# Field attention with a dense tower: the square stored in partition order, and a new order of work in the tail

## The edit

The square's store writes partition p to row p of its DRAM block, and the loads find row 4q+g at 32g+q, in place of a store that puts the rows in order. In the tail the maximum and the exponential read the scores out of PSUM. The tail's y matmuls are issued before the output layer of the first 384 rows, and the first-layer half that needs only the features comes after that layer. The second layer of the last 128 rows has the rows as the stationary operand and the weights as the moving one, with the bias added by a matmul of ones; one VectorE operation then does relu, the product with w3 and the sum. Two of the four first-layer relus of these rows go to VectorE, and the output is stored in two parts. ScalarE's copies of gathered fields into `emb` walk fields innermost in place of rows.

```diff
+TAIL_BANK = 3
+LAST_BANKS = (6, 7, 0, 1)
+OUT_BANK = 2
...
             def store_square(u):
 
                 t, first, n = min(u, TILES - 1), (0 if u == 0 else FIELDS), (LOWER * LOWER if u == 0 else SQUARE - FIELDS)
-                dst = AP(tensor=square_dram, offset=t * TILE * SQUARE + first,
-                         ap=[[SQUARE, QUAD], [QUAD * SQUARE, 32], [1, n]])
+                dst = AP(tensor=square_dram, offset=t * TILE * SQUARE + first, ap=[[SQUARE, TILE], [1, n]])
                 sp.wait_ge(s_square, u + 1)
                 sp.dma_start(dst, square0 if u == 0 else square[:, FIELDS:SQUARE]).then_inc(s_square_out, 16)
...
             def stacked_square(row, n):
+
                 first, lane = (0, LOWER) if row < TILE else (FIELDS, FIELDS)
-                return AP(tensor=square_dram, offset=row * SQUARE + first,
-                          ap=[[lane, LOWER], [STACK * SQUARE, n], [1, LOWER]])
+                at = row // TILE * TILE + 32 * (row % QUAD) + row % TILE // QUAD
+                return AP(tensor=square_dram, offset=at * SQUARE + first,
+                          ap=[[lane, LOWER], [SQUARE, n], [1, LOWER]])
...
             store_square(TILES - 1)
+            sp.wait_ge(s_exp, TILES)
+            sp.dma_start(w3_row, AP(tensor=w3.tensor, offset=0, ap=[[0, 128], [1, HID2]])).then_inc(s_rowload, 16)
+            sp.dma_start(b2_row, b2.rearrange("(o n) -> o n", o=1)).then_inc(s_rowload, 16)
             for j in range(CUT_EVENTS):
                 y_loads(TILES - 1, j)
...
-            sp.wait_ge(s_mlpact, 14)
-            sp.dma_start(out.rearrange("b o -> o b"), y_sb).then_inc(s_out, 16)
-            sp.wait_ge(s_out, 16)
+            sp.wait_ge(s_mlpact, 7)
+            sp.dma_start(out[0:EARLY, :].rearrange("b o -> o b"), y_sb).then_inc(s_out, 16)
+            sp.wait_ge(s_last, 1)
+            sp.dma_start(out[EARLY:BATCH, :], y_last[:, :]).then_inc(s_out, 16)
+            sp.wait_ge(s_out, 32)
...
             def softmax_max(u):
-                dve.wait_ge(s_sc_out, u + 1)
-                nc.vector.tensor_reduce(neg_max[:, :], scores[:, :], axis=AX, op=ALU.max,
-                                        negate=True).then_inc(s_max, 1)
+                if u < TILES:
+                    dve.wait_ge(s_sc_out, u + 1)
+                    nc.vector.tensor_reduce(neg_max[:, :], scores[:, :], axis=AX, op=ALU.max,
+                                            negate=True).then_inc(s_max, 1)
+                else:
+                    dve.wait_ge(s_scores, ALL // 2)
+                    nc.vector.tensor_reduce(neg_max[:, :], pp[:, SCX:SCX + 2, 0:PAIRS // 2], axis=mybir.AxisListType.XY,
+                                            op=ALU.max, negate=True).then_inc(s_max, 1)
...
+            for m in (1, 3):
+                dve.wait_ge(s_mlp, 8 + m)
+                nc.vector.tensor_scalar(h1[:, m * BATCH + EARLY:(m + 1) * BATCH], pp[:, LAST_BANKS[m], 0:TILE],
+                                        b1_sb[:, m:m + 1], 0.0, ALU.add, ALU.max).then_inc(s_mlpvec, 1)
+            dve.wait_ge(s_rowload, 32)
+            dve.wait_ge(s_mlp, 12)
+            nc.vector.scalar_tensor_tensor(out=weighted, in0=pp[:, OUT_BANK, 0:HID2], scalar=0.0, in1=w3_row,
+                                           op0=ALU.max, op1=ALU.mult, accum_out=y_last[:, :]).then_inc(s_last, 1)
...
                 f, n = XFIELDS * j, group_size(j)
                 dst = AP(tensor=emb[t % 3], offset=f,
-                         ap=[[TILE * (WIDE0 if t % 3 == 0 else WIDE), 128], [1, n], [WIDE, TILE]])
-                src = pp[:, bank, 0:n * TILE].rearrange("p (f b) -> p f b", b=TILE)
+                         ap=[[TILE * (WIDE0 if t % 3 == 0 else WIDE), 128], [WIDE, TILE], [1, n]])
+                src = pp[:, bank, 0:n * TILE].rearrange("p (f b) -> p b f", b=TILE)
                 nc.scalar.activation(dst, src, ACT.Copy).then_inc(s_copied, 1)
 
             def emb_repeat(t, part, copied):
...
                 act.wait_ge(s_max, t + 1)
                 wait(act, s_square, t)
-                nc.scalar.activation(expd[:, :], scores[:, :], ACT.Exp, bias=neg_max[:, 0:1],
-                                     accum_out=total[:, 0:1]).then_inc(s_exp, 1)
+                if t < TILES:
+                    nc.scalar.activation(expd[:, :], scores[:, :], ACT.Exp, bias=neg_max[:, 0:1],
+                                         accum_out=total[:, 0:1]).then_inc(s_exp, 1)
+                else:
+                    nc.scalar.activation(expd[:, :].rearrange("p (c n) -> p c n", c=2), pp[:, SCX:SCX + 2, 0:PAIRS // 2],
+                                         ACT.Exp, bias=neg_max[:, 0:1], accum_out=total[:, 0:1]).then_inc(s_exp, 1)
...
-            scores_out(TILES)
-
             act.wait_ge(s_mlpload, 80)
             exponentials(TILES)
...
+            def hidden1(c0, n, m, bank):
+                nc.scalar.activation(h1[:, m * BATCH + c0:m * BATCH + c0 + n], pp[:, bank, 0:n], ACT.Relu,
+                                     bias=b1_sb[:, m:m + 1]).then_inc(s_mlpact, 1)
+
+            for m in range(4):
+                act.wait_ge(s_mlp, m + 1)
+                hidden1(0, EARLY, m, m)
+            for m in range(2):
+                act.wait_ge(s_mlp, 4 + m + 1)
+                nc.scalar.activation(h2[:, m * BATCH:m * BATCH + EARLY], pp[:, m, 0:EARLY], ACT.Relu,
+                                     bias=b2_sb[:, m:m + 1]).then_inc(s_mlpact, 1)
             act.wait_ge(s_mlp, 7)
             act.wait_ge(s_z, YEVENTS * (TILES - 1))
-            nc.scalar.activation(y_sb[:, 0:EARLY], pp[0:1, 2, 0:EARLY], ACT.Copy).then_inc(s_mlpact, 1)
-            hidden1(EARLY, TILE, 7, lambda m: pp[:, m, 0:TILE])
-            hidden2(EARLY, TILE, 11, lambda m: pp[:, AUX - 1 + m, 0:TILE])
-            act.wait_ge(s_mlp, 14)
-            nc.scalar.activation(y_sb[:, EARLY:BATCH], pp[0:1, SCX, 0:TILE], ACT.Copy).then_inc(s_mlpact, 1)
+            nc.scalar.activation(y_sb, pp[0:1, OUT_BANK, 0:EARLY], ACT.Copy).then_inc(s_mlpact, 1)
+            for m in (0, 2):
+                act.wait_ge(s_mlp, 8 + m)
+                hidden1(EARLY, TILE, m, LAST_BANKS[m])
...
-                layer1(0, EARLY, m, (0, 1))
-            layer2(0, EARLY, lambda m: pp[:, m, 0:EARLY], 0)
-            layer3(0, EARLY, pp[0:1, 2, 0:EARLY], 4)
-
-            pe.wait_ge(s_mlpact, 6)
-            for m in (0, 1, 3):
-                layer1(EARLY, TILE, m, (0,))
-            pe.wait_ge(s_mlpact, 7)
-            layer1(EARLY, TILE, 2, (0,))
+                layer1(0, EARLY, m, m, (0, 1))
+            for c in range(4):
+
+                pe.wait_ge(s_mlpact, max(c + 1, 2))
+                for m in range(2):
+                    last = nc.tensor.matmul(pp[:, m, 0:EARLY], w2_sb[:, c, m * 128:(m + 1) * 128],
+                                            h1[:, c * BATCH:c * BATCH + EARLY], start=(c == 0), stop=(c == 3))
+                    if c == 3:
+                        last.then_inc(s_mlp, 1)
 
             pe.wait_ge(s_tail_rows, 16)
             pe.wait_ge(s_tail_mat, 16 * STACK)
-            pe.wait_ge(s_sc_out, TILES + 1)
+            pe.wait_ge(s_ymul, YEVENTS * (TILES - 1) + CUT_EVENTS)
             for j in range(TPARTS):
                 for c in range(YSTACKS):
-                    last = nc.tensor.matmul(pp[:, AUX - 1 + j, c * STACKED:(c + 1) * STACKED],
+                    last = nc.tensor.matmul(pp[:, TAIL_BANK + j, c * STACKED:(c + 1) * STACKED],
                                             tail_rows[:, YSTACKS * j + c, :], tail_mat[:, YSTACKS * j + c, :],
                                             start=True, stop=True)
                 last.then_inc(s_tail_y, 1)
+
+            for c in range(2):
+                pe.wait_ge(s_mlpact, 4 + c + 1)
+                last = nc.tensor.matmul(pp[0:1, OUT_BANK, 0:EARLY], w3_sb[:, c:c + 1], h2[:, c * BATCH:c * BATCH + EARLY],
+                                        start=(c == 0), stop=(c == 1))
+            last.then_inc(s_mlp, 1)
+
+            pe.wait_ge(s_exp, TILES + 1)
+            for m in range(4):
+                layer1(EARLY, TILE, m, LAST_BANKS[m], (0,))
+            pe.wait_ge(s_ones, 1)
+            pe.wait_ge(s_rowload, 32)
+            pe.wait_ge(s_mlpact, 7)
+            nc.tensor.matmul(pp[:, OUT_BANK, 0:HID2], ones[:, :], b2_row, start=True, stop=False)
+
             pe.wait_ge(s_z, YEVENTS * (TILES - 1) + CUT_EVENTS)
             pe.wait_ge(s_tail_z, TPARTS)
             for m in range(4):
-                layer1(EARLY, TILE, m, (1,))
-            layer2(EARLY, TILE, lambda m: pp[:, AUX - 1 + m, 0:TILE], 7)
-            layer3(EARLY, TILE, pp[0:1, SCX, 0:TILE], 11)
+                layer1(EARLY, TILE, m, LAST_BANKS[m], (1,))
+            for c in range(4):
+                if c % 2 == 0:
+                    pe.wait_ge(s_mlpact, 8 + c // 2)
+                else:
+                    pe.wait_ge(s_mlpvec, c // 2 + 1)
```

(25 more changed lines are left out.)

## The computation

```python
inner = x[:, row] * x[:, col]                       # 512 x 528 x 128
fm = relu(einsum('bpd,ad->bpa', inner, attn_W) + attn_b)
scores = einsum('ba,bpa->bp', gnn_feature, fm)
attn = softmax(scores, axis=1)
z = concatenate([gnn_feature, einsum('bp,bpd->bd', attn, inner) * 100.0], axis=1)
h = concatenate([z, gnn_feature], axis=1)           # 512 x 384
h = maximum(h @ W_top1 + b_top1, 0.0)               # 512 x 512
h = maximum(h @ W_top2 + b_top2, 0.0)               # 512 x 256
y = h @ W_top3                                      # 512 x 1
```

## Where the time went without the edit

| what | before |
|---|---|
| median of 3 runs | 647.52 us (647.17 to 648.93) |
| the profiled execution | 648.83 us, span 647.0 us, mean granted TensorE clock 0.982 |
| TensorE matmuls busy | 613.1 us (95%) |
| VectorE busy | 559.7 us (86%) |
| ScalarE busy | 518.3 us (80%) |
| GpSimd busy | 233.4 us (36%) |
| the chain that ended last | PE 82%, issue 5%, DMA 4%, DVE 3%, POOL 2% |
| of it, square_scratch<-square | 3% |

### Its profile

The page is one execution under the profiler, slowest core; times in us unless marked ns, Lnnn a source line. Parts: engine busy times, 40 slices in busy tenths (PEclk is TensorE's granted clock), DMA queues, the critical chain, the costliest instruction groups (busy, mean ns, idle before and its releaser), DMA issues.

```text
span 647.0 us, 11747 instructions
## 1 busy us (share of the span) xinstructions
PE 613.1 (95%) x4697; PEld 442.9 (68%) x4697; DVE 559.7 (86%) x359; ACT 518.3 (80%) x626; POOL 233.4 (36%) x143
## 2 busy tenths in 40 slices
PE   2599999999999999999999999999999999997976
PEld 1267787877767777767667777777666777765746
DVE  3398899899999999999999999999999999997512
ACT  3389999999898899887899899887898777894531
POOL 6784788848888288886000000000000000000000
PEclk9989999999999999999999999999999999997996
DMA  2113111131114512112102101000004411013110
GB/s 63 47 33 147 27 34 33 31 147 30 29 33 105 181 30 70 50 50 89 67 4 73 42 8 35 21 21 2 1 11 123 127 29 42 2 33 83 22 40 6
DMA packets 44026, 32.68 MB, mean 51 GB/s; under 512 B 22789, under 2 KB 40325, under 8 KB 43462
## 3 DMA queue, kind: packets, MB, share of 16 engines
q1 hardware_dynamic: 39174, 14.90, 9.3%
q0 software_dynamic: 4800, 17.05, 8.2%
HBM read 20.85 MB, written 11.08 MB: 49 GB/s over the span
## 4 chain that ended last, share of the span: by engine, by line
PE 82%; issue 5%; DMA 4%; DVE 3%; POOL 2%; ACT 1%; SPq 1%; DVEq 0%; ACTq 0%
PE pp L772 34%; PE pp L757 23%; PE pp L803 17%; PE pp L813 4%; DMA square_scratch<-square 3%; POOL rows L329 2%; DVE low L412 2%; PE pp L723 2%; PE pp L856 1%; PE pp L846 1%; PE pp L889 1%; DVE prod L386 1%; ACT fm L619 1%; DMA ymat<-square_scratch 1%; SPq L287 0%
## 5 line engine op out<-in xcount | busy, mean ns | idle before, releaser
L619 ACT ACTIVATE fm<-pp,attn_b_sb 128x944 f32<-128x944 f32 (+8 forms) x384 | 311.1, 854 | 81.6 <-PE pp L772 45.4
L386 DVE TENSOR_TENSOR prod<-emb 128x2112 f32<-128x2112 f32 (+2 forms) x128 | 301.7, 2357 | 29.6 <-ACT emb L557 18.9
L412 DVE TENSOR_TENSOR low<-prod,high 128x1416 fp32r<-128x1416 f32 (+2 forms) x128 | 207.7, 1623 | 22.1 <-ACT high L611 20.8
L345 POOL DMA_INDIRECT rows<-in_tbl_dram,ids_sb x99 | 185.7, 1876 | 50.4 <-issue 28.7
L757 PE MATMUL pp<-prod,wT 128*128 128x348 f32 (+2 forms) x512 | 183.2, 480 | 3.7 <-DVE prod L386 2.5
L611 ACT ACTIVATE high<-prod 128x1416 fp32r<-128x1416 f32 (+2 forms) x128 | 178.4, 1394 | 2.6 <-DVE prod L386 2.6
L772 PE MATMUL pp<-high,w_hi 128*128 128x472 f32 (+2 forms) x384 | 169.1, 440 | 0.0
L772 PE MATMUL pp<-high,w_lo 128*128 128x472 f32 (+2 forms) x384 | 144.6, 377 | 0.0
L772 PE MATMUL pp<-low,w_hi 128*128 128x472 f32 (+2 forms) x384 | 144.3, 376 | 0.0
L757 PEld LDWEIGHTS pp<-prod,wT 128*128 128x128 f32 x512 | 92.4, 191 | 60.8 <-issue 29.7
L803 PE MATMUL pp<-fm,diag 128*32 128x264 f32 (+2 forms) x2560 | 127.8, 344 | 0.1
(11 more groups left out here) (68 smaller groups left out, 162.4 us busy)
## 6 DMA issues: line engine op xcount, KB each, us to landing
rows_scratch<-rows POOLq DMA_DIRECT2D x4, 2048.0 KB, 6.8
yrows<-rows_scratch SPq DMA_DIRECT2D x29, 256.0 KB
rows<-in_tbl_dram,ids_sb POOLq DMA_INDIRECT x132, 2.9
square_scratch<-square SPq DMA_DIRECT2D x4, 528.0 KB
ymat<-square_scratch SPq DMA_DIRECT2D x116, 16.0 KB
rows<-in_W_top_dram SPq DMA_DIRECT2D x1, 768.0 KB, 4.7
emb<-rows_scratch SPq DMA_DIRECT2D x1, 768.0 KB, 7.9
square_scratch<-ytmp SPq DMA_DIRECT2D x1, 512.0 KB
```

What stands on the lines that cost most here:

```text
L345: pool.indirect_dma_start(out=rows[:, f, :], out_offset=None, in_=tables[f], in_offset=bass.IndirectOffsetOnAxis(ap=ids_sb[:, t, f:f + 1], ...
L386: return nc.vector.tensor_tensor(o, a, b, ALU.mult)
L412: nc.vector.tensor_tensor(low[:, s, 0:YBANKS * sh.ycols].rearrange("p (c g i) -> p c g i", c=YBANKS, g=sh.rows), split_pairs(n), high[:, s ...
L619: return nc.scalar.activation(dst, src, ACT.Relu, bias=attn_b_sb[:, 0:1])
```

## Expected

Matrix work was taken as almost gapless until 614 us, leaving TensorE's waits behind the square's store and re-read, late and in the tail. Tile 3 and tail: 647.5 - 4.5 - 10 = 633 us, range 628.5 to 640.

## On the chip

New time over old: 0.9839, so faster.

The changed kernel takes 637.48 us (median of 4 runs, 636.38 to 637.9) against 647.4 us before: a ratio of 0.9839, 95% interval 0.9819 to 0.9859. The profiled execution took 637.9 us, its span is 636.1 us where it was 647.0 us, and the mean granted clock went from 0.982 to 0.991.

What follows compares the result with a forecast made beforehand.

Steps and rivals of the forecast that it cites:

- The old store kept only four DMA engines busy; 128 rows would use all.: Square's store: engines 0.24 busy, all 16 expected; 8 us of transfer become 2, so a store takes 4 to 5 us.
- In tile 3, the last tile, the removal of TensorE's wait gives 4.5 us, because VectorE was nearly full there.: Tile 3: faster store removes TensorE's 3.44 us wait and half-clock multiply; VectorE busy 30.38 of 35 us, so 4 to 5.
- The tail ends some 10.6 us earlier, before the price of the output store.: Tail: earlier, full-clock y gives some 9 us; second layer and one VectorE operation add savings, moved layers cost about 1.
- The expected loss of 1 us: Tail: early rows' output layer, first-layer half and bias row follow y and outlast VectorE's sums by about 1 us.
- the expected 0.6 us: Tail: one VectorE operation replaces what stood between the second layer's end and the output's issue, saving 0.6 us.
- 128 output packets of four bytes may cost 0.6 us.: Last output store: its 128 four-byte packets may cost as much as the single VectorE operation saves, 0.6 us.
- ScalarE's copies into `emb` get 0.4 us shorter and give nothing back.: Copies into emb: may shorten by some 0.4 us each, but return nothing where TensorE is full.
- The way to the other side: the store stays slow, and the layers moved behind y run at half clock and cost 2 to 3 us.: Store stays at 10 us, moved layers at half clock cost 2 to 3 us more: about 650 us; chance of slower 0.04.
- the second layer at full clock: Tail: the second layer, 3.63 us, becomes about 2 us at full clock.

## Review

### Why the prediction was right, and where one term failed

The prediction was 633 us, range 628.5 to 640; measured were 637.48 us. The direction and the main cause held. **The main cause of the gain is the square's store: with one outer count of 128 in its destination pattern, in place of 4, it takes 2.7 us instead of 10.4 us, and that alone takes the kernel from 647.8 to 634.89 us.** The rest of the change gains about 4 us more in the tail and then loses 7 us in the last output store, so that the whole is slower than the store's part alone. That the sum came within 4.5 us owes something to luck: up to the output's issue the kernel gained 18.0 us where the prediction's terms give about 15, and the last store then took back 7.1 us where 0.6 had been counted. Without the second error the time would have been near 631 us.

- *The old store kept only four DMA engines busy; 128 rows would use all.* Right. The share of the 16 engines went from 0.24 to 0.8 and more in the middle of the store, and the time from 10.4 to 2.7 us; 4 to 5 us had been expected. The old store ended in four late steps of its semaphore (the counter that it raises and that the queue waits for), the new one in sixteen. The packets of the rows also got shorter, from 233 to 162 ns in the mean of the last store; the edit changes the number of engines and the order of the rows in DRAM together, and no run separates what each gives to the time. The Trainium skill, page "DMA: Bandwidth & Descriptors", section "Why a DMA increments its semaphore by 16 and not by 1", states a rule for this: the number of engines is the largest count up to 16 that divides the slowest dimension of both patterns. By that rule the old pattern gets 4 engines and the new one 16; the trace agrees, with four and sixteen late steps of the semaphore.
- *In tile 3, the last tile, the removal of TensorE's wait gives 4.5 us, because VectorE was nearly full there.* The mechanism was right and the size too small: from the fourth store to the last score 41.06 us became 34.99 us, 6.1 us less. The 3.44 us of idleness went, and so did the slow records behind it, which the prediction left out: the y multiply went from 2.04 to 1.05 us and the nine multiplies after it from 3.54 to 1.93 us, 6.0 us together. VectorE did fill up (7.00 of 7 us and 7.89 of 8 us), but TensorE was just as full beside it, so the deduction for it was wrong.
- *The tail ends some 10.6 us earlier, before the price of the output store.* It was 11.5 us. y started with no wait, since its loads went out at 613.81 while the second layer of the early rows still ran, and TensorE never fell from full clock: 24 y records in 2.84 us instead of 5.35 us. The expected loss of 1 us came too: the layers put behind y ended at 624.06, VectorE's sums at 623.17. The one VectorE operation saved the expected 0.6 us: 0.56 us from the second layer's end to the issue (626.94 to 627.50) instead of 1.17 us.
- *128 output packets of four bytes may cost 0.6 us.* This is the term that failed. The store took 8.6 us to the end of the span instead of 1.5 us, 7.1 us more, and it stands at the very end, where nothing covers it. Sent as one packet of 128 other words that already lie on one partition, with all else as in the change, it took 1.5 us and the kernel 630.31 us. With the 128 words 4096 bytes apart it took 1.8 us (630.75 us), side by side in the same scratch tensor 7.3 us (635.65 us). So it is the writes to neighbouring addresses that are slow to complete, not 128 packets as such: the store's sixteen semaphore steps come between 2.7 and 8.2 us after the issue, and with the words far apart all between 1.25 and 1.41 us. Why this is so is not shown by any run.
- *ScalarE's copies into `emb` get 0.4 us shorter and give nothing back.* Right as far as it can be seen: a copy of 512 columns went from 1110 to 684 ns, ScalarE's busy time from 518.3 to 505.4 us, and the fourth store was issued at 572.78 instead of 573.16 us; the kernel with the new store and the old copies reached it at 573.77, four others with the new copies at 571.79 to 573.64, so such differences lie within those between runs. No run has this part alone.
- *The way to the other side: the store stays slow, and the layers moved behind y run at half clock and cost 2 to 3 us.* With the old store put back into the changed kernel it took 654.04 us, slower than before, but for another reason: its output was issued at 645.15, no later than before (645.49), and its output store then took 8.15 us. The moved layers ran at a granted clock of 1.00 and outlasted VectorE's sums by 1.2 us (641.70 against 640.52); from the last score to the issue this kernel even needed 1.8 us less than before (29.5 instead of 31.3 us), and it had lost 1.4 us ahead of the last score. So the half clock and the 2 to 3 us were wrong.

The second layer of the last rows took 1.95 us instead of 3.63 us, but the trace gives this to the clock rather than to its new form: before, it ran at a granted clock of 0.54 (640.7 to 644.3 us), and 0.54 of 3.63 us is 1.96 us.

```profile
640.70:644.30 3.60, 3.60 (x16) 3.43 (x16) 0.00 (x0) 0.67 (x3) 0.00 (x0) 0.54 0.00 0
```

With the store's order alone changed, and the old order and form of the tail, TensorE idles 2.4 us for VectorE's sums, and its clock then falls, as the stretches of that run show (granted clock third from the end):

```profile
624.50:626.90 2.40, 0.04 (x2) 0.04 (x1) 2.24 (x4) 0.00 (x0) 0.00 (x0) 0.97 0.00 0
626.90:628.70 1.80, 1.80 (x8) 1.80 (x9) 0.00 (x0) 0.89 (x3) 0.00 (x0) 0.50 0.00 0
628.70:631.40 2.70, 2.66 (x18) 2.46 (x16) 0.00 (x0) 0.81 (x3) 0.00 (x0) 0.73 0.00 0
```

In the whole change the layers put behind y fill this gap, and the clock stays at 1.00 from 618.12 to 627 us. The prediction had counted the second layer at full clock, but the moved layers as a loss alone; that they keep the clock up was not foreseen. It is part of the 4.1 us by which the changed tail is shorter than that run's, of which y's earlier start makes 2.6 us (10.35 instead of 12.92 us after the last score) and the single VectorE operation 0.6 us.

### What to carry to other kernels

Read the DMA share during a slow transfer: a share near 4/16 on a large store can mean that its access pattern keeps most engines out, and here the same bytes with an outer count of 128 took a quarter of the time. Ask then where anything waits for it: the first three stores of the run got faster too (the second let the queue go on 2.7 us after its issue, before 10.4 us), and up to the fourth store's issue the kernels still differ by 0.4 us only. A re-read that TensorE waits for cost the wait and then the slow clock after it, so price both. Look at the last store by itself: a few hundred bytes written as many words to neighbouring addresses cost more here than all that the new tail had gained, and 128 words that lay on one partition went out in 1.5 us, the time to bring them there not counted.

### What the runs showed of the hardware that was not expected

A store of 128 four-byte words to neighbouring addresses in DRAM moved its packets in about 0.2 us and then took 7.5 us more until the program ended, its sixteen semaphore steps spread over 5.5 us; with the words 4096 bytes apart the steps came within 0.2 us and the program ended 1.8 us after the issue. The Trainium skill, page "DMA: Bandwidth & Descriptors", section "Anatomy of one DMA — SWDGE (gpsimd) path", says that most of a small transfer's time is the confirmation from the target memory; that the 7.5 us follow the packets fits it, but the page puts the whole fixed cost at about 2 us, which this store exceeds, and that section is about transfers that GpSimd issues, while this one went out through SyncE's queue. The same page's "Specifications" say that transfers below 512 bytes are done as read-modify-write; both stores write four bytes at a time, so this alone does not give the difference between 1.8 and 7.3 us.
